# Order of SyncE's transfers and of one ScalarE step in a scan layer, and a relu split over two engines

## Chip, cores and metric

The kernel runs on one core of a Trainium2 chip. The metric is the device time of the whole kernel in microseconds (us). Before the change it is 9825.99 us, the median of 3 runs (9824.95 to 9838.23 us).

## What is computed

Two layers work on x, 16 images of 64x64 pixels with 96 channels. Layer 0 adds a convolution block (upsampling, two channel products with a polynomial between them, downsampling) and then a feed-forward block. Layer 1 adds a state-space scan and then the same kind of feed-forward block. The two blocks that the change touches, cut down:

```python
# feed-forward; q_mul rounds to 8-bit floats, q_acc to 16-bit floats
def _qlinear(x, W, b):
    y = q_acc(jnp.einsum('bsk,nk->bsn', q_mul(x), q_mul(W)))
    return q_acc(y + q_mul(b))
h = jax.nn.relu(_qlinear(x, W1, b1))
y = _qlinear(h, W2, b2)

# scan layer (the core of it)
delta = jax.nn.softplus(dt @ W_dt.T + b_dt)
dA = jnp.exp(delta[..., None] * A)
dBu = delta[..., None] * Bm[:, :, None, :] * xc[..., None]
def step(h, inp):
    dA_t, dBu_t, C_t = inp
    h = dA_t * h + dBu_t
    return h, jnp.einsum('bdn,bn->bd', h, C_t)
```

## The kernel before, in words

Four blocks run one after the other: `conv_layer`, `quantized_mlp` (first feed-forward), `mamba_layer` (the scan layer), `quantized_mlp` again. In each, every engine has an instruction list of its own, in an order written out by hand, and semaphores join the lists.

**Scan layer.** Two images at a time are cut into chunks of 512 pixels: COUNT = 64 chunks n. A chunk has N = 16 steps i, each for two of the 16 states of each of two images, and each step works on JB = 3 blocks of channels. While chunk n is scanned, the same lists prepare chunk n+1. In step i:
- VectorE (body at L1312): `inflow_of` (L1269) for step i+1, blocks 0 and 1; `scan` (L1285), three hardware scans of 512 columns. In steps 10, 11, 12 it puts `to_dx` (L1290) for chunk n+1 ahead of the third scan. In step 3 comes `to_gated` (L1296), in step 4 `to_result` (L1301), in step 6 `statistics` (L1254, L1259), ahead of the scan.
- ScalarE (body at L1458): `copy_b` (L1414) for step i+2, which puts a row of B into PSUM, and `decay_of` (L1425) for step i+1, three exponentials. These write the one set of PSUM banks that the scan reads, so the first two wait for the second scan of the step before, and the third for the third. Between them stand the parts of chunk n+1: `to_raw` (L1368), `silu_of_xc`, `silu_of_gate`, `to_dbc` (L1382), `to_v` (L1388, L1389), and the terms of softplus, `to_e` (L1393), `to_log` (L1398, L1399), `to_back` (L1404), then `to_delta` (L1408).
- GpSimd: `carry` (L1571), the product of the state with C (L1576), `inflow_of` for step i+2, block 2 (L1555), in this order.
- TensorE: `accumulate` (L1665) folds the products of a pair of steps; `project_in` (L1619, L1622), `project_out` (L1673), `project_dbc` (L1630), `skip` (L1658), `project_v` (L1639), and in steps 9, 10, 11 `sum_delta` (L1650), which adds the four softplus terms of one block. All the preparation shares one PSUM bank, so `sum_delta` of block 1 waits until both ScalarE and VectorE have read block 0.
- SyncE issues all transfers (body at L1195): rows of B (`load_b`, L1164) and of C (`load_c`, L1169), two DMAs each, into rings of 4 slots, and `spread_out` (L1177), four DMAs for each block of channels, which lay delta and delta*x out for the scan of chunk n+1. It waits at L1122 for the product of step i (`part_ready`), issues C for step i+4 and B for step i+5, and only then, in steps 10, 11, 12, the spread of block i-10, which waits for `delta_ready` and `dx_ready`. The next chunk's first `decay_of` and GpSimd's `inflow_of` wait for the spreads.

**Feed-forward.** 128 steps of 512 pixels, ring `tok` of U = 8 slots. In step g VectorE does `relu` of step g-1 (three `tensor_scalar`, L784, and the cast to 8 bits, L787), `normalize` for g+2 (L773, L775) and `statistics` for g+4 (L765). ScalarE does `root` (L814), three copies of the hidden sums to 16 bits (L822) with `quantize` (L827) between them, and `to_o16` of g-2 (L833). GpSimd does `aggregate` (L864 to L870) and `add` (L877, L880), which writes the result into the slot of `tok` that held the input. SyncE stores that slot, waits until the store of the step before has finished, and loads step g+7 (L713, L718). TensorE does four transposes (L905), three products (L911) and twelve (L918).

## Time and profile before

| | us |
|---|---|
| median of 3 runs | 9825.99 |
| the profiled execution, its own time | 9845.37 |
| its span, first to last instruction | 9843.2 |
| convolution layer, up to | 2475 |
| first feed-forward, its 128 casts | 2489.3 to 3031.5 |
| scan layer, first to last scan | 3149.5 to 9254.9 |
| second feed-forward, its 128 casts | 9293.3 to 9835.5 |
| VectorE busy | 7685.6 (78%) |
| TensorE busy | 7560.3 (77%) |
| GpSimd busy | 6224.4 (63%) |
| ScalarE busy | 5994.3 (61%) |
| mean granted clock of TensorE | 0.872 |

The profiled execution took 19.4 us longer than the median of the runs, 0.2%. Busy shares are averages over four blocks with different limits; the scan layer alone is 62% of the time, and it is read by its chunks, the feed-forward by its steps.

### The profile page before, as it was taken

Reading aid. Unit: us, or ns where it says so; the run is one execution under the profiler, and the core shown is the slowest. Engines: PE = TensorE matmul, PEld = TensorE weight load, DVE = VectorE, ACT = ScalarE, POOL = GpSimd, SP = SyncE. Lnnn points to the kernel's source line nnn. Section 1 sums busy time; section 2 is a strip of 40 time slices with the busy share of each in tenths; the row PEclk is TensorE's granted clock in tenths of the full one; section 3 lists DMA queues with packets and bytes.
Section 4 is the critical chain, followed back from the end, with each engine's and each line's share of the span. In section 5 each row is a group of like instructions: output and inputs, shape, how many; then the busy total and the mean of one; then the engine's idle time right before and its main releaser. Section 6 shows DMA issues by size and latency. Waiting matters only on the chain. (4 is left out here: it accounts for less than half of the span.)

```text
span 9843.2 us, 158806 instructions
## 1 busy us (share of the span) xinstructions
PE 7560.3 (77%) x38534; PEld 4012.6 (41%) x38534; DVE 7685.6 (78%) x10627; ACT 5994.3 (61%) x9862; POOL 6224.4 (63%) x5957
## 2 busy tenths in 40 slices
PE   7999999999565777777777777777777777777665
PEld 5777777777342232332323233232222223222244
DVE  4555555564895888888888888888888888888898
ACT  3544444444564666666666666666666666666465
POOL 0111111110784888888888888888888888888787
PEclk9999999999766888888888888888888888888666
DMA  2120221210322444444444444444444444444322
GB/s 40 33 39 14 38 39 27 38 26 13 92 93 76 130 126 134 124 137 129 130 134 126 135 124 136 131 128 135 127 135 125 134 133 127 136 125 133 97 92 89
DMA packets 759906, 979.87 MB, mean 100 GB/s; under 512 B 295737, under 2 KB 394810, under 8 KB 759450
## 3 DMA queue, kind: packets, MB, share of 16 engines
q1 hardware_dynamic: 759450, 975.39, 35.2%
q14 instruction: 365, 2.99, 0.1%
q8 instruction: 91, 1.49, 0.1%
HBM read 664.61 MB, written 109.05 MB: 79 GB/s over the span
## 5 line engine op out<-in xcount | busy, mean ns | idle before, releaser
L1285 DVE TENSOR_TENSOR_SCAN mamba_state<-mamba_ps,mamba_carry,mamba_inflow 128x512 f32<-128x512 f32 x3072 | 3732.2, 1265 | 170.1 <-ACT mamba_ps L1425 166.5
L1576 POOL TENSOR_TENSOR mamba_state<-mamba_state,mamba_c_all 128x1536 f32<-128x1536 f32 x1024 | 3522.9, 3440 | 188.2 <-POOL mamba_carry L1571 188.2
L1425 ACT ACTIVATE mamba_ps<-mamba_spread,mamba_a_neg 128x512 f32 (+1 forms) x3072 | 1976.4, 682 | 841.9 <-DVE mamba_state L1285 724.3
L1665 PE MATMUL mamba_ps<-mamba_state,mamba_fold 128*64 128x512 f32 x6144 | 1676.4, 645 | 87.2 <-POOL mamba_state L1576 87.2
L482 POOL COPY conv_staged<-conv_wide 64x240 f32 x640 | 285.3, 446 | 2109.9 <-PE conv_ps L506 1712.1
L1555 POOL TENSOR_TENSOR mamba_inflow<-mamba_spread,mamba_b_all 128x512 f32<-128x512 f32 x1024 | 1301.9, 1271 | 197.2 <-DMA mamba_spread<-mamba_raw 197.2
L1269 DVE TENSOR_TENSOR mamba_inflow<-mamba_spread,mamba_ps 128x1024 f32<-128x1024 f32 x1024 | 1250.3, 1221 | 156.7 <-DVE mamba_state L1285 50.0
L1619 PE MATMUL mamba_ps<-mamba_u_t,mamba_w_taps 96*64 96x512 f32 x2304 | 873.8, 719 | 364.2 <-ACT mamba_u_t L1361 213.1
L408 ACT ACTIVATE conv_slope<-conv_ps,conv_coef 128x500 f32<-128x500 f32 x960 | 730.2, 767 | 574.1 <-PE conv_ps L515 527.4
L283 DVE TENSOR_TENSOR conv_poly<-conv_ps,conv_slope 128x500 f32<-128x500 f32 x960 | 647.4, 678 | 537.2 <-ACT conv_slope L408 535.4
L1665 PEld LDWEIGHTS mamba_ps<-mamba_state,mamba_fold 128*64 128x64 f32 x6144 | 488.2, 145 | 1169.2 <-issue 918.4
L523 PEld LDWEIGHTS conv_ps<-conv_w_t,conv_poly 128*100 128x100 f32 x9600 | 883.9, 168 | 91.2 <-issue 77.0
L523 PE MATMUL conv_ps<-conv_w_t,conv_poly 128*100 128x96 f32 x9600 | 907.9, 253 | 0.0
L515 PE MATMUL conv_ps<-conv_fine,conv_w_t 97*128 97x500 f32 x1920 | 871.2, 590 | 18.1 <-DVE conv_fine L279 18.1
L1650 PE MATMUL mamba_ps<-mamba_raw,mamba_ident 128*128 128x512 f32 x768 | 522.4, 769 | 418.8 <-ACT mamba_back L1404 311.1
L1414 ACT COPY mamba_ps<-mamba_b_all 128x512 f32<-128x512 f32 x1024 | 607.4, 593 | 336.1 <-DMA mamba_b_all<-bc_rows 262.6
L822 ACT CAST mlp_h<-mlp_ps 128x512 f16<-128x512 f32 x768 | 423.3, 591 | 410.7 <-PE mlp_ps L911 410.7
L1571 POOL TENSOR_TENSOR mamba_carry<-mamba_state,mamba_ones 128x3 f32<-128x3 f32 x1024 | 199.0, 194 | 654.1 <-DVE mamba_state L1285 648.3
L1619 PEld LDWEIGHTS mamba_ps<-mamba_u_t,mamba_w_taps 96*64 96x64 f32 x2304 | 263.2, 162 | 835.4 <-issue 571.4
L905 PE MATMUL mlp_ps<-mlp_ident,mlp_normed 128*96 128x128 f32 x1024 | 223.7, 358 | 441.9 <-DVE mlp_normed L775 433.7
L515 PEld LDWEIGHTS conv_ps<-conv_fine,conv_w_t 97*128 97x128 f32 x1920 | 341.3, 191 | 323.0 <-issue 320.6
L1290 DVE TENSOR_TENSOR mamba_raw<-mamba_ps,mamba_xc 128x512 f32<-128x512 f32 x192 | 131.2, 683 | 428.5 <-ACT mamba_raw L1408 428.5
(127 smaller groups left out, 10941.0 us busy)
## 6 DMA issues: line engine op xcount, KB each, us to landing
mamba_b_all<-bc_rows SPq DMA_DIRECT2D x2048, 128.0 KB, 2.8
mamba_c_all<-bc_rows SPq DMA_DIRECT2D x2048, 128.0 KB, 2.9
mamba_spread<-mamba_raw SPq DMA_DIRECT2D x768, 256.0 KB, 4.0
mlp_tok<-x SPq DMA_DIRECT2D x256, 192.0 KB, 2.4
conv_raw<-in_x SPq DMA_DIRECT2D x16, 1536.0 KB, 16.0
conv_image<-in_x SPq DMA_DIRECT2D x32, 768.0 KB, 9.0
x<-conv_image SPq DMA_DIRECT2D x32, 768.0 KB, 7.4
x<-mlp_tok SPq DMA_DIRECT2D x128, 192.0 KB, 1.9
```

Source lines behind the costliest of these rows:

```text
L283: v.tensor_tensor(poly[:, odd, j, :], ps[:, 2 + j, 0:GN], slope[:, j, :], ALU.mult).then_inc(emptied[2 + j], 1)
L408: s_.activation(slope[:, j, :], ps[:, 2 + j, 0:GN], ACT.Identity, bias=coef[:, j, 1:2], scale=coef[:, j, 2:3]).then_inc(slope_ready, 1)
L515: t.matmul(ps[:, 2 + j, 0:GN], w1_t[:, j * 128:(j + 1) * 128], fine[:, odd, :], start=True, stop=True).then_inc(filled[2 + j], 1)
L523: ins = t.matmul(ps[0:GRID, 5 + odd, g * C:(g + 1) * C], poly[:, odd, j, g * GRID:(g + 1) * GRID], w2_t[:, j, :], start=j == 0, stop=j == ...
L1269: v.tensor_tensor(inflow[:, i % 2, 0:DVE_J, :], spread_of(n, i % 2, 1)[:, 0:DVE_J, :], ps[:, B_BANK, :].unsqueeze(1).to_broadcast([128, DV ...
L1285: v.tensor_tensor_scan(state[:, i % STATES, j, :], ps[:, DECAY_BANK + j, :], inflow[:, i % 2, j, :], start, ALU.mult, ALU.add).then_inc(st ...
L1414: s_.copy(ps[:, B_BANK, :], b_all[:, i % C_SLOTS, :]).then_inc(b_copied, 1)
L1425: ins = s_.activation(ps[:, DECAY_BANK + j, :], spread_of(n, i % 2, 0)[:, j, :], ACT.Exp, scale=a_neg[:, j, i // 2:i // 2 + 1])
L1555: g_.tensor_tensor(inflow[:, i % 2, DVE_J:JB, :].rearrange("p j t -> p (j t)"), spread_of(n, i % 2, 1)[:, DVE_J, :], b_all[:, i % C_SLOTS, :],
L1576: g_.tensor_tensor(state[:, i % STATES, :, :], state[:, i % STATES, :, :], c_all[:, i % C_SLOTS, :].unsqueeze(1).to_broadcast([128, JB, T] ...
L1619: ins = t.matmul(ps[rows, BANK_7, :], w_taps[:, tap, j * 64:(j + 1) * 64], u_t[:, b, tap:tap + T], start=tap == 0, stop=tap == TAPS - 1)
L1665: ins = t.matmul(ps[64 * b:64 * b + 64, j, :], fold[:], state[:, (pair * 2 + b) % STATES, j, :], start=False, stop=pair == N // 2 - 1)
```

## The change

In the feed-forward the third of the three relu instructions goes from VectorE to ScalarE, as the last operation of a step there, and `r_16` gets a second slot. GpSimd's last sum goes to a ring of its own, `result`, of 4 slots, so that a slot of `tok` is free when that sum is done; SyncE stores from that ring and loads step g+8 at once, without a wait for an earlier store. GpSimd now waits for the store of four steps before.

In the scan layer SyncE issues a step's spread first, then the row of B, on two waits of its own (`inflow_2_ready` and `b_copied` of step i+1, the two readers of the slot), then waits for `part_ready` and issues the row of C. The token load goes from step 15 to step 9. ScalarE does `to_back` of block 0 in step 8 in front of `to_e` of blocks 1 and 2, and not in step 9.

```diff
@@ -636,6 +637,7 @@
 
         ps = ctx.enter_context(nc.psum_tensor(f"{name}_ps", [128, 8, BANK], F32))
         tok = sb("tok", [128, U, PER, C])
+        result = sb("result", [128, R_SLOTS, PER, C])
         normed = sb("normed", [128, 2, PER, C])
         stats = sb("stats", [128, 2, PER, 6])
         rstds = ps[:, STAT_BANK, 0:2 * PER].rearrange("p (s i) -> p s i", s=2)
@@ -648,7 +650,7 @@
         stds = sb("stds", [128, 2, PER])
         x_q = sb("x_q", [C, 2, GROUP], E5M2)
         h_16 = sb("h_16", [128, 2, HB, GROUP], F16)
-        r_16 = sb("r_16", [128, HB, GROUP], F16)
+        r_16 = sb("r_16", [128, 2, HB, GROUP], F16)
         h_q = sb("h_q", [128, 2, HB, GROUP], E5M2)
         o_16 = sb("o_16", [128, 2, PER, C], F16)
         y_16 = sb("y_16", [128, 2, PER, C], F16)
@@ -668,7 +670,7 @@
         weights_loaded = sem("weights_loaded")
         weights_ready = sem("weights_ready")
         loaded = [sem(f"tokens{s}_loaded") for s in range(U)]
-        stored = [sem("even_stored"), sem("odd_stored")]
+        stored = [sem(f"result{s}_stored") for s in range(R_SLOTS)]
         stats_ready = sem("stats_ready")
         paired = sem("paired")
         moments_ready = sem("moments_ready")
@@ -715,7 +723,8 @@
             def store(q, k):
                 g, s = q * U + k, k % U
                 sp.wait_ge(result_ready, g + 1 + SEED)
-                sp.dma_start(out_g[bass.ds(g, 1)].rearrange("g p i c -> (g p) i c"), tok[:, s, :, :]).then_inc(stored[s % 2], 16)
+                sp.dma_start(out_g[bass.ds(g, 1)].rearrange("g p i c -> (g p) i c"), result[:, s % R_SLOTS, :, :]
+                             ).then_inc(stored[s % R_SLOTS], 16)
 
             def before():
                 for k in range(U):
@@ -724,22 +733,20 @@
             def body(q, k):
 
                 store(q, k)
-                sp.wait_ge(stored[(k - 1) % 2], (q * (U // 2) + (k + 1) // 2) * 16)
-                load(q, k + U - 1)
-
+                load(q, k + U)
+
+            for s in range(R_SLOTS):
+                sp.sem_inc(stored[s], 16)
             before()
-            store(0, 0)
             last = GROUPS - U
             turns = last // U
             with sp.Fori(0, turns) as q:
-                for k in range(1, U + 1):
+                for k in range(U):
                     body(q, k)
-            for k in range(1, 1 + last % U):
-                body(turns, k)
-            for g in range(last + 1, GROUPS):
+            for g in range(last, GROUPS):
                 store(0, g)
-            for s in range(2):
-                sp.wait_ge(stored[s], GROUPS // 2 * 16)
+            for s in range(R_SLOTS):
+                sp.wait_ge(stored[s], (GROUPS // R_SLOTS + 1) * 16)
 
         @block.vector
         def _(dve):
@@ -780,11 +787,12 @@
                 g, s = q * U + k, k % U
                 dve.wait_ge(h16_ready, (g + 1) * HB)
                 dve.wait_ge(hq_ready, g + SEED)
-                for j in range(HB):
-                    own.mark(v.tensor_scalar(r_16[:, j, :], h_16[:, s % 2, j, :], b1_q[:, j:j + 1], 0.0, ALU.add, ALU.max))
+                for j in range(HB - 1):
+                    own.mark(v.tensor_scalar(r_16[:, s % 2, j, :], h_16[:, s % 2, j, :], b1_q[:, j:j + 1], 0.0, ALU.add, ALU.max))
                 own.wait()
                 dve.wait_ge(o16_ready, g + 1)
-                v.tensor_copy(h_q[:, s % 2, :, :], r_16[:], saturate=False).then_inc(hq_ready, 1)
+                dve.wait_ge(r16_ready, g + 1)
+                v.tensor_copy(h_q[:, s % 2, :, :], r_16[:, s % 2, :, :], saturate=False).then_inc(hq_ready, 1)
 
             statistics(0, 0)
             statistics(0, 1)
@@ -821,6 +829,13 @@
                 act.wait_ge(hidden_ready, g * HB + j + 1)
                 s_.copy(h_16[:, k % 2, j, :], ps[:, H_BANK + j, :]).then_inc(h16_ready, 1)
 
+            def relu(q, k):
+
+                g, j = q * U + k, HB - 1
+                act.wait_ge(h16_ready, (g + 1) * HB)
+                s_.activation(r_16[:, k % 2, j, :], h_16[:, k % 2, j, :], ACT.Relu, bias=b1_q[:, j:j + 1]
+                              ).then_inc(r16_ready, 1)
+
             def quantize(q, k):
 
                 s = k % U
@@ -850,6 +866,8 @@
                     to_h16(q, k, 2)
                 if has(g, 2):
                     to_o16(q, k - 2)
+                if has(g, 0):
+                    relu(q, k)
 
             over_steps(act, step)
 
@@ -876,8 +894,10 @@
                 pool.wait_ge(result_ready, g + 1)
                 nc.gpsimd.tensor_tensor(y_16[:, s % 2, :, :], o_16[:, s % 2, :, :],
                                         b2_q[:].unsqueeze(1).to_broadcast([128, PER, C]), ALU.add).then_inc(y16_ready, 1)
+                pool.wait_ge(stored[s % R_SLOTS], (q * (U // R_SLOTS) + k // R_SLOTS + 1) * 16)
+                settle(pool)
                 pool.wait_ge(y16_ready, g + 1 + SEED)
-                nc.gpsimd.tensor_tensor(tok[:, s, :, :], tok[:, s, :, :], y_16[:, s % 2, :, :],
+                nc.gpsimd.tensor_tensor(result[:, s % R_SLOTS, :, :], tok[:, s, :, :], y_16[:, s % 2, :, :],
                                         ALU.add).then_inc(result_ready, 1)
 
             pool.sem_inc(result_ready, SEED)
@@ -1194,9 +1214,21 @@
 
             def body(n, first, last):
                 for i in range(N):
+                    ahead = i + C_SLOTS + 1
                     if i == N - C_SLOTS - 1 and not last:
                         sp.wait_ge(bc_stored, (n + 2) * 16)
                         settle(sp)
+                    if i in (10, 11, 12) and not last:
+                        spread_out(n + 1, i - 10)
+                    if ahead < N or not last:
+                        sp.wait_ge(inflow_2_ready, n * N + i + 2)
+                        settle(sp)
+                        sp.wait_ge(b_copied, n * N + i + 2)
+                        settle(sp)
+                        if ahead < N:
+                            load_b(n, ahead)
+                        else:
+                            load_b(n + 1, ahead - N)
                     if i < N - C_SLOTS or not last:
                         sp.wait_ge(part_ready, n * N + i + 1)
                         settle(sp)
@@ -1204,17 +1236,11 @@
                         load_c(n, i + C_SLOTS)
                     elif not last:
                         load_c(n + 1, i + C_SLOTS - N)
-                    if i < N - C_SLOTS - 1:
-                        load_b(n, i + C_SLOTS + 1)
-                    elif not last:
-                        load_b(n + 1, i + C_SLOTS + 1 - N)
                     if i == 5 and not last:
                         store_bc(n + 1)
-                    if i in (10, 11, 12) and not last:
-                        spread_out(n + 1, i - 10)
                     if i == 7 and not first:
                         store(n - 1)
-                    if i == 15 and not first and not (isinstance(n, int) and n + SLOTS - 1 >= COUNT):
+                    if i == 9 and not first and not (isinstance(n, int) and n + SLOTS - 1 >= COUNT):
                         sp.wait_ge(stored, n * 32)
                         sp.wait_ge(tokens_loaded, (n + SLOTS - 1) * 32)
                         load(n + SLOTS - 1)
@@ -1499,9 +1525,9 @@
                         if i == 7:
                             to_v(n + 1, 2)
                         if i == 8:
+                            to_back(n + 1, BLOCK_0, 1)
                             to_e(n + 1, BLOCKS_1_2, 2)
                         if i == 9:
-                            to_back(n + 1, BLOCK_0, 1)
                             to_back(n + 1, BLOCKS_1_2, 2)
                     if more:
                         if i == 9:
```

Left out are the declarations of the new semaphores and of `settle`, a semaphore increment that marks a wait as done, and ScalarE's wait for the weights ahead of the first step.

## Rows read from the trace of the kernel before

**Rows 1.** Windows of stages: us, then PE, PEld, DVE, ACT, POOL busy, PEclk, DMA share, GB/s

```profile
2489.28:3031.52 542.24, 333.81 (x2406) 226.93 (x2404) 493.57 (x1625) 332.88 (x758) 440.86 (x869) 0.70 0.29 89
3149.47:9254.88 6105.41, 4467.99 (x13808) 1769.29 (x13806) 5306.27 (x5465) 4130.87 (x6723) 5034.97 (x3502) 0.86 0.44 130
9293.34:9835.53 542.19, 339.91 (x2406) 229.68 (x2404) 494.73 (x1626) 332.38 (x758) 438.35 (x869) 0.68 0.28 89
```

**Rows 2.** Waits, scan layer: engine line <- releaser: us in total, times, longest

```profile
DVE mamba_raw L1290 <- ACT mamba_raw L1408: 360.0, 126, 5.6
...
ACT mamba_ps L1414 <- DMA mamba_b_all<-bc_rows: 262.6, 138, 4.4
...
DVE mamba_tok L1301 <- PE mamba_ps L1673: 114.4, 60, 2.2
...
ACT mamba_ps L1425 <- DMA mamba_spread<-mamba_raw: 109.8, 63, 2.1
...
ACT mamba_raw L1368 <- PE mamba_ps L1619: 39.3, 31, 1.5
```

**Rows 3.** Timeline of VectorE over one chunk: start, us, operation, count, idle before

```profile
6021.00 3.63 DVE L1285 TENSOR_TENSOR_SCAN mamba_state<-mamba_ps,mamba_carry,mamba_inflow 128x512 f32<-128x512 f32 x3 [1.60 <-ACT mamba_ps L1425]
...
6043.15 3.63 DVE L1285 TENSOR_TENSOR_SCAN mamba_state<-mamba_ps,mamba_carry,mamba_inflow 128x512 f32<-128x512 f32 x3 [0.72 <-ACT mamba_ps L1425]
...
6049.17 0.55 DVE L1301 TENSOR_TENSOR mamba_tok<-mamba_tok,mamba_ps 128x384 f32 x1 [1.94 <-PE mamba_ps L1673]
...
6063.17 3.63 DVE L1285 TENSOR_TENSOR_SCAN mamba_state<-mamba_ps,mamba_carry,mamba_inflow 128x512 f32<-128x512 f32 x3 [0.47 <-ACT mamba_ps L1425]
...
6077.95 2.46 DVE L1285 TENSOR_TENSOR_SCAN mamba_state<-mamba_ps,mamba_carry,mamba_inflow 128x512 f32<-128x512 f32 x2
6085.42 0.69 DVE L1290 TENSOR_TENSOR mamba_raw<-mamba_ps,mamba_xc 128x512 f32<-128x512 f32 x1 [5.01 <-ACT mamba_raw L1408]
```

**Rows 4.** Timeline of ScalarE in the same chunk

```profile
6039.95 0.59 ACT L1414 COPY mamba_ps<-mamba_b_all 128x512 f32<-128x512 f32 x1 [4.17 <-DMA mamba_b_all<-bc_rows]
...
6059.91 0.69 ACT L1388 ACTIVATE mamba_raw<-mamba_ps,mamba_b_dt 128x512 f32<-128x512 f32 x1 [2.79 <-PE mamba_ps L1639]
...
6072.49 1.04 ACT L1393 ACTIVATE mamba_raw<-mamba_logs 128x1024 f32<-128x1024 f32 x1
...
6077.69 1.56 ACT L1404 ACTIVATE mamba_back<-mamba_back 128x512 f32<-128x512 f32 x2
...
6084.63 0.59 ACT L1408 COPY mamba_raw<-mamba_ps 128x512 f32<-128x512 f32 x1 [4.49 <-PE mamba_ps L1650]
```

**Rows 5.** Timeline of TensorE in the same chunk

```profile
6050.73 2.79 PE L1630 MATMUL mamba_ps<-mamba_xc,mamba_w_x 128*76 x6 [1.71 <-ACT mamba_xc L1374]
...
6078.44 2.07 PE L1650 MATMUL mamba_ps<-mamba_raw,mamba_ident 128*128 128x512 f32 x2 [4.88 <-ACT mamba_back L1404]
```

**Rows 6.** Windows of TensorE's first and second sum of the chunk, columns as Rows 1

```profile
6078.44:6084.59 6.15, 6.15 (x8) 2.37 (x8) 1.97 (x2) 1.66 (x4) 5.02 (x8) 0.60 0.43 131
6086.26:6089.93 3.67, 3.67 (x10) 1.48 (x12) 3.54 (x4) 1.44 (x3) 2.37 (x2) 1.00 0.00 0
```

**Rows 7.** Timeline of SyncE's queue: first and third spread of the chunk

```profile
6094.15 3.54 SPq L1177 DMA_DIRECT2D mamba_spread<-mamba_raw  x4
...
6108.61 3.49 SPq L1177 DMA_DIRECT2D mamba_spread<-mamba_raw  x4
```

**Rows 8.** Groups of instructions, first feed-forward layer, 2520 to 3000 us

```profile
L784 DVE TENSOR_SCALAR mlp_r<-mlp_h,mlp_b_q 128x512 f16<-128x512 f16 x337 | 127.9, 433 | 0.2
...
L877 POOL TENSOR_TENSOR mlp_y<-mlp_o,mlp_b_q 128x384 f16<-128x384 f16 x113 | 103.4, 915 | 56.1 <-ACT mlp_o L833 55.5
...
L765 DVE BATCH_NORM_STATS2 mlp_stats<-mlp_tok 128x6 f32<-128x96 f32 x448 | 82.8, 248 | 35.3 <-DMA mlp_tok<-x 33.7
```

**Rows 9.** Group of ScalarE over the whole span: 128x512 with a bias column

```profile
L1389 ACT ACTIVATE mamba_logs<-mamba_ps,mamba_b_dt 128x512 f32<-128x512 f32 x192 | 130.7, 681 | 0.0
```

**Rows 10.** Timeline of VectorE in one feed-forward step

```profile
2868.97 1.52 DVE L784 TENSOR_SCALAR mlp_r<-mlp_h,mlp_b_q 128x512 f16<-128x512 f16 x3
```

More of the change, by code:

```diff
@@ L624, in quantized_mlp @@
     U = 8
+    R_SLOTS = 4
     SEED = 2
@@ L680, in quantized_mlp @@
         h16_ready = sem("h16_ready")
+        r16_ready = sem("r16_ready")
         hq_ready = sem("hq_ready")
@@ L685, in quantized_mlp @@
         result_ready = sem("result_ready")
+        settled = sem("settled")
         dve_own = sem("dve_own")
@@ L698, in over_steps, with settle @@
                 step(0, g, g)
+        def settle(eng):
+            eng.sem_inc(settled, 1)
         def has(g, lag):
@@ L834, in to_o16 @@
                         ).then_inc(o16_ready, 1)
+            act.wait_ge(weights_ready, 3)
             act.sem_inc(o16_ready, SEED)
```

## The prediction

> **What bounds the kernel now.** I read the windows of the stages first. The scan layer takes 6105.4 us for 64 chunks, 95.4 us each, and VectorE works 5306/64 = 82.9 us of each, GpSimd 5035/64 = 78.7 us, ScalarE 64.5 us [rows 1]. So VectorE is the nearest bound, but some 12.5 us of every chunk are not its work. A feed-forward takes 542.2 us from its first to its 128th cast, 4.27 us a step, and in a step VectorE works 493.6/128 = 3.86 us, GpSimd 3.44, ScalarE 2.60 [rows 1]. The change leaves the convolution alone.
>
> Next the waits of the scan layer, to see what fills the 12.5 us. VectorE waits for delta, in front of L1290, 360.0 us in all, 5.7 us a chunk; for the output product, in front of L1301, 114.4 us, 1.8 us a chunk; ScalarE waits for the spread 109.8 us in 63 waits, 1.7 us at each start of a chunk, and 262.6 us for rows of B, once up to 4.4 us [rows 2].
>
> Last, the timelines of one chunk, to see whose turn each wait is. VectorE has three long ones in it: 1.60 us in front of the first scan of the chunk, 1.94 us in front of the second result, 5.01 us in front of the first L1290 [rows 3]. On ScalarE, `to_delta` at 6084.63 had waited 4.49 us for TensorE, so ScalarE was free at 6080.14 [rows 4]. TensorE's sum had waited 4.88 us for `to_back`, so TensorE was free at 6073.56 [rows 5]. The longest wait of the chunk is thus an order of ScalarE's list: `to_back` of block 0 stands behind work that the first sum does not need.
>
> **The first softplus term sooner.** `to_back` of block 0 moves in front of `to_e`, which starts at 6072.49; the two `to_back` together take 1.56 us, and the one of 1024 columns among them is as long as `to_e`, 1.04, so block 0's takes 0.52 [rows 4]. Block 0's is then done at 6073.0 to 6073.1, before TensorE is free at 6073.56, so the sum starts 4.88 us earlier. It took 6.15 us [rows 6]; even at that it ends at 6079.7, before ScalarE is free at 6080.14, whose list is no longer and no shorter than before. `to_delta` takes 0.59, so delta is there at 6080.7. VectorE's first two scans end at 6077.95 + 2.46 = 6080.41 [rows 3]. The wait falls from 5.01 to 0.3 us. A price: everything of ScalarE between the two places is 0.52 us later, among it the exponentials of step 10, whose scan has no wait now and would get one of about 0.4. That does not add up with the 0.3, as both end at the same `to_delta`. Gain 4.65 us a chunk.
>
> **The spreads sooner.** Now the first is issued at 6094.15, though the first L1290 ended at 6086.1, since SyncE waits for the product of step 10 and issues C and B ahead of it; the third goes at 6108.61 and takes 3.49 us to issue [rows 7]. After the change each follows its own L1290, which come about 5.5 us apart (3.63 us of scans [rows 3], the inflow and one L1290). The third is issued at about 6098 or before, some 10 us sooner. That covers the 1.60 us of VectorE and the 1.7 of ScalarE [rows 2, 3] with 8 us to spare. What is late next is ScalarE's evacuation of TensorE's first input product (L1368 behind L1619): it waits already in 31 of the chunks, 39.3 us in all [rows 2], and ahead of it nothing will wait for the spread. I take 0.4 us back for it: gain 1.2 us, between 0.9 and 1.6.
>
> Each spread puts 3.5 us of issuing in front of SyncE's B and C of that step. Four slots give these rows some three steps, 15 us, so it is hidden. Should it not be, the wait is ScalarE's in front of L1414. The two extra waits for B are fulfilled ahead of `part_ready`, as GpSimd does L1555 of step i+1 before L1576 of step i, so nothing behind them in SyncE's list is held. The token load in step 9 stands 1 us in front of the first spread's issue, which waits for L1290 anyway: nothing.
>
> **B's rows sooner.** The row for step 5 comes first in a chunk instead of behind `part_ready` and C, and the wait of 4.17 us for it [rows 4] goes. Behind it are the 0.72 us in front of the scan of step 4 and, over TensorE's products, the 1.94 us in front of the second result [rows 3]. But the latter comes back. From the end of the second scan of step 4 (6043.15 + 2.42 = 6045.6) runs a chain that leaves VectorE's results aside: exponentials, silu with its table load, TensorE's L1630, L1658 and a fold, 9.14 us from 6050.73 to 6059.87, then ScalarE's L1388, which waits 2.79 us for it, and the exponentials, after which the scan of step 7 starts at 6063.17 [rows 3 to 5]. That is 17.6 us, of which VectorE works 15.2. So the 1.94 us turn into a longer wait of the scan of step 7. What is left is the 0.72, and not in each chunk: I take 0.3, between 0 and 0.7.
>
> Sum without anything lost: 4.65 + 1.2 + 0.3 = 6.15 us a chunk.
>
> **TensorE's clock.** TensorE gets more idle in one piece in two places. The first sum of this chunk came after 4.88 us of idleness and ran at a mean granted clock of 0.60, 6.15 us; the second came soon behind and ran at 1.00, 3.67 us: 2.5 us between the two levels, 1.2 and 2.4 GHz [rows 5, 6]. After the change the first sum follows a fold directly, and it is the second that comes after idleness: the first ends at 6077.2 to 6079.7, the second waits for L1290, until 6081.4. L1630 has 1.71 us of idleness before it [rows 5]; the products before it will end 3 to 4 us sooner, and so it will have about 5. Each place can lose 0 to 2.5 us; both lie on the path, with some 0.5 us to spare at the second sum. I take 1.4 for L1630's chain and 1.1 for the second sum, near the middle, because the idleness is like that of the row in one place and shorter in the other.
>
> The Trainium skill (TensorE: Matmul & The Clock Gate, Part 1) has the array fall to half rate after idleness and climb after sustained work. By that rule both places pay in full, and the chunk gains 1.65 us; if neither did, it would gain 6.15.
>
> Per chunk 6.15 - 2.5 = 3.65 us, times 63 chunks with a successor: **-230 us**.
>
> **Feed-forward.** VectorE waits 35.3 us for tokens in 112 steps, 0.31 us each; that goes, since the load is issued a step earlier while its slot is free. A relu is 127.9/112/3 = 0.38 us; taken off, VectorE needs 4.27 - 0.31 - 0.38 = 3.58 us a step [rows 8]. ScalarE gets one of at most 0.68 us (nearest row: 128x512 with a bias column [rows 9]) on its 2.60: 3.3. The cast waits for it only a step later. GpSimd waits 56.1/113 = 0.50 us a step for L833 [rows 8], so it fills 4.27 - 0.50 = 3.77 and is the next bound; its new wait and increment run beside L877 or cost up to 0.1. What keeps it from being reached is that VectorE's 16-bit instructions and GpSimd hold each other: three relus took 1.52 us in one step, against 0.43 for the mean one [rows 8, 10]. I take 3.92 us, between 3.77 and 4.2: 0.35 x 256 steps = **-90 us** (-18 to -128).
>
> **Sum.** The profiled execution took 9845.4 us; 9845.4 - 230 - 90 = 9525. It stood 19.4 us above the median of the runs, so 9506 us is forecast for the median.
>
> **Rivals.**
> - *The clock costs nothing* (22%). TensorE's other work keeps the level up. For it: L1630 itself ran fast, 2.79 us for 6, behind 1.71 us of idleness [rows 5]. Against: the row after 4.88 us. Then 63 x 6.15 = 387, with 90: 9349 us.
> - *The waits move* (11%). L1290 now waits in steps 11 and 12 for the second and third sum, which hang on the one bank and take turns with VectorE, and L1630's chain pays too: 1.5 us a chunk remains. 9845.4 - 95 - 90 - 19.4 = 9641 us. For it: 5.7 us a chunk in all against 5.01 in the first wait show that the later sums are nearly late already.
> - *The feed-forward gives little* (10%). GpSimd and VectorE take turns, and a relu less changes the turns only: 4.2 us a step, -18 us, so 9578 us. The Trainium skill (SBUF — State Buffer, "Who interferes with whom") calls it an exclusive lock for a whole instruction; the stretched relus agree.
> - *The change doesn't do what it says* (2%). The spreads are held by `dx_ready` and `to_back` by a late exponential: within 0.2% of now. Against: the free times above.
> - *Slower* (5%). In steps 5 and 6, L1630's chain takes 9.14 us, with matmuls as long as at 1.00 [rows 5, 6]. If the low level covers all of it, it takes up to 9.1 us more; less the 6.15 that are gained, and with 1.1 at the second sum, a chunk loses 4.1: 9845.4 + 258 - 90 - 19.4 = 9994 us. It decides from 6.5 us more in this chain, as the feed-forward's 90 us are 1.4 us a chunk. Against: the fold in it has no wait, so TensorE is busy and should climb.
>
> **How the numbers follow.** The forecast, 9506 us, has 50%, its own range 9420 to 9590. With the case of the free clock and with the one of moved waits the range is 9310 to 9640; the low end also takes B at 0.7, spreads at 1.6 and GpSimd's 3.77. 0.2%, 20 us, is about what a measurement of this kernel can tell from no change. Faster by more: 50 + 22 + 11 + 10 = 93%; within it 2%; slower 5%.
>
> **What would show it.** Right: L1290's first wait under 1 us; the wait of ScalarE and GpSimd for the spread gone, the third spread issued within 1 us of its L1290; ScalarE's wait in front of L1414 for B near zero; the result's wait gone, and the scan of step 7 waiting 2 us or more; chunks of 91 to 92.5 us; in the feed-forward no wait for tokens, and GpSimd idle under 0.2 us a step. Wrong: L1290's wait in steps 11 and 12 above 2 us each, a granted clock of 1.00 in both sums and L1630's chain, or a feed-forward step above 4.1 or below 3.7 us.

## The result, and the profile after

The changed kernel takes 9656.81 us, the median of 4 runs (9654.13 to 9657.36). Beside runs of the kernel before of 9827.65 us the ratio is 0.9824, with a 95% interval of 0.9809 to 0.984: 171 us faster. It lies above the stated range of 9310 to 9640 us, and the gain is about half of the 320 us that were forecast.

Windows of the three stages after, columns as in rows 1:

```profile
2476.09:2989.60 513.51, 334.59 (x2407) 226.69 (x2404) 502.54 (x1499) 407.57 (x886) 428.58 (x866) 0.70 0.30 94
3105.13:9095.18 5990.05, 4526.90 (x13810) 1748.99 (x13806) 5300.10 (x5465) 4122.53 (x6723) 5036.93 (x3502) 0.85 0.46 132
9132.95:9646.58 513.63, 334.79 (x2407) 226.99 (x2405) 500.95 (x1499) 407.45 (x886) 429.82 (x866) 0.70 0.30 94
```

The scan layer takes 5990.1 us in place of 6105.4, a feed-forward 513.5 in place of 542.2 [rows 1]: 115 + 57 = 172 us. VectorE's work in the scan layer is the same 5300 us; so only waits have gone, 1.83 us a chunk, where 3.65 were forecast. Which ones? The waits of the scan layer, columns as in rows 2:

```profile
DVE mamba_state L1311 <- ACT mamba_ps L1451: 335.2, 158, 5.4
PE mamba_ps L1676 <- DVE mamba_raw L1316: 283.4, 63, 4.5
...
PE mamba_ps L1656 <- ACT mamba_xc L1400: 236.0, 62, 4.1
...
DVE mamba_raw L1316 <- ACT mamba_raw L1434: 194.6, 126, 2.7
```

The reader is to see what is missing and what has grown. The waits for B's rows, for the spread and for the output product [rows 2] are gone. L1316, the old L1290, waits 194.6 us in place of 360.0. But VectorE's scans (L1311) wait 335.2 us for the exponentials. The groups of instructions over the whole run, before and after, put the two side by side:

```profile
L1285 DVE TENSOR_TENSOR_SCAN mamba_state<-mamba_ps,mamba_carry,mamba_inflow 128x512 f32<-128x512 f32 x3072 | 3732.2, 1265 | 170.1 <-ACT mamba_ps L1425 166.5 <-issue 0.9 <-DVE mamba_inflow L1269 0.7
```

```profile
L1311 DVE TENSOR_TENSOR_SCAN mamba_state<-mamba_ps,mamba_carry,mamba_inflow 128x512 f32<-128x512 f32 x3072 | 3733.9, 1266 | 340.4 <-ACT mamba_ps L1451 339.5 <-issue 0.9
```

And TensorE waits 236.0 us in front of L1656, the old L1630. VectorE's timeline over a chunk:

```profile
5982.47 0.69 DVE L1316 TENSOR_TENSOR mamba_raw<-mamba_ps,mamba_xc 128x512 f32<-128x512 f32 x1
...
5990.04 0.69 DVE L1316 TENSOR_TENSOR mamba_raw<-mamba_ps,mamba_xc 128x512 f32<-128x512 f32 x1 [1.97 <-ACT mamba_raw L1434]
...
5996.39 0.69 DVE L1316 TENSOR_TENSOR mamba_raw<-mamba_ps,mamba_xc 128x512 f32<-128x512 f32 x1 [0.76 <-ACT mamba_raw L1434]
...
6035.89 3.63 DVE L1311 TENSOR_TENSOR_SCAN mamba_state<-mamba_ps,mamba_carry,mamba_inflow 128x512 f32<-128x512 f32 x3
6039.43 0.99 DVE L1327 TENSOR_TENSOR mamba_tok<-mamba_tok,mamba_ps 128x384 f32 x2
...
6058.82 3.63 DVE L1311 TENSOR_TENSOR_SCAN mamba_state<-mamba_ps,mamba_carry,mamba_inflow 128x512 f32<-128x512 f32 x3 [5.35 <-ACT mamba_ps L1451]
...
6074.13 2.46 DVE L1311 TENSOR_TENSOR_SCAN mamba_state<-mamba_ps,mamba_carry,mamba_inflow 128x512 f32<-128x512 f32 x2 [0.54 <-ACT mamba_ps L1451]
```

The first L1316 of a chunk (5982.47) does not wait at all, against 5.01 us [rows 3]. The second waits 1.97, the third 0.76. The result behind the scan of step 4 (6039.43) has no wait. The scan of step 7 (6058.82) waits 5.35 us, against 0.47. From the second scan of step 4 (6035.89 + 2.42 = 6038.31) to that scan it is 20.5 us; it was 17.6. TensorE in the same stretch:

```profile
5983.31 2.05 PE L1676 MATMUL mamba_ps<-mamba_raw,mamba_ident 128*128 128x512 f32 x2 [4.51 <-DVE mamba_raw L1316]
5985.15 1.91 PE L1676 MATMUL mamba_ps<-mamba_logs,mamba_ident 128*128 128x512 f32 x2
...
6033.73 5.92 PE L1699 MATMUL mamba_ps<-mamba_w_out,mamba_state 128*128 128x192 f32 x24
6043.45 5.40 PE L1656 MATMUL mamba_ps<-mamba_xc,mamba_w_x 128*76 x6 [3.80 <-ACT mamba_xc L1400]
6048.64 3.10 PE L1684 MATMUL mamba_ps<-mamba_xc,mamba_d_diag 128*128 x6
```

L1656 takes 5.40 us behind 3.80 us of idleness, against 2.79 behind 1.71 [rows 5]; L1684 takes 3.10, where its twin before (L1658) took 2.74. Those are the 2.9 us by which the chain got longer in this chunk. The granted clock (the column behind the busy times, 1.00 for the full 2.4 GHz and 0.50 for 1.2) shows why. First the old L1630, then, after the change, L1656 and the second and third sum:

```profile
6050.73:6053.40 2.67, 2.67 (x7) 1.02 (x8) 2.67 (x4) 2.49 (x3) 1.18 (x1) 1.00 0.29 84
```

```profile
6043.45:6048.64 5.19, 5.19 (x6) 1.67 (x7) 4.92 (x20) 4.81 (x6) 4.60 (x4) 0.50 0.27 101
...
5983.31:5989.20 5.89, 5.89 (x8) 2.32 (x8) 4.63 (x4) 1.94 (x4) 5.16 (x9) 0.61 0.64 178
5991.93:5995.63 3.70, 3.70 (x10) 1.43 (x8) 3.58 (x3) 2.63 (x6) 3.45 (x2) 1.00 0.66 180
```

Over all chunks, before and after, by the groups of instructions:

```profile
L1630 PE MATMUL mamba_ps<-mamba_xc,mamba_w_x 128*76 x366 | 175.2, 616 | 109.7 <-ACT mamba_xc L1374 109.7
```

```profile
L1656 PE MATMUL mamba_ps<-mamba_xc,mamba_w_x 128*76 x366 | 293.4, 967 | 232.9 <-ACT mamba_xc L1400 232.9
```

A matmul took 967 ns in place of 616; with six of each, and L1684's 622 against 593, that is 2.3 us a chunk. This is an average of two cases: behind the same 3.8 us of idleness L1656 takes 5.40 us in one chunk and 4.2 in the next, in turns, and the scan of step 7 waits 5.36 and 3.85 us, 4.6 on average. The second sum (5983.31, eight matmuls to 5989.2) comes behind 4.51 us of idleness and takes 6 us, as the first one did before [rows 6].

In the feed-forward, groups of instructions of the first block from 2520 to 2980 us:

```profile
L791 DVE TENSOR_SCALAR mlp_r<-mlp_h,mlp_b_q 128x512 f16<-128x512 f16 x227 | 156.1, 728 | 0.0
...
L895 POOL TENSOR_TENSOR mlp_y<-mlp_o,mlp_b_q 128x384 f16<-128x384 f16 x113 | 103.7, 918 | 44.5 <-ACT mlp_o L848 42.3
...
L772 DVE BATCH_NORM_STATS2 mlp_stats<-mlp_tok 128x6 f32<-128x96 f32 x448 | 82.1, 247 | 0.0
```

The wait for tokens (L772, 35.3 us before [rows 8]) is gone. But two relus (L791) keep VectorE busy for 156.1 us in 113 steps, 1.38 us a step, where three took 1.14. VectorE is busy for 502.5 us in the block, where it was 493.6 with a relu more in each step [rows 1]. One step of VectorE, and what GpSimd does beside it:

```profile
2803.53 1.67 DVE L791 TENSOR_SCALAR mlp_r<-mlp_h,mlp_b_q 128x512 f16<-128x512 f16 x2
```

```profile
2803.15 0.92 POOL L895 TENSOR_TENSOR mlp_y<-mlp_o,mlp_b_q 128x384 f16<-128x384 f16 x1 [0.80 <-ACT mlp_o L848]
2804.14 0.91 POOL L900 TENSOR_TENSOR mlp_result<-mlp_tok,mlp_y 128x384 f32<-128x384 f32 x1
```

The two relus take 1.67 us; the first ends 0.15 us behind GpSimd's L895 and the second 0.15 us behind L900. Between 2520 and 2960 us all 141 relus that took over 0.6 us end like that, shortly behind an instruction of GpSimd (0.15 us in the median). The 36 that had none of its two sums (L895, L900) beside them took 0.34 us each.

### The profile page after: what moved, and what is told of

Its sections match the earlier page's. It is cut to its first block and busy times, and to the rows that moved or that the text cites. A ratio compares the mean times of both kernels' runs of the same rounds, so it can differ in the third digit from the quotient of the medians.

```text
span 9654.6 us, 161394 instructions
## 1 busy us (share of the span) xinstructions
PE 7598.1 (79%) x38534; PEld 3976.5 (41%) x38534; DVE 7692.3 (80%) x10371; ACT 6139.3 (64%) x10118; POOL 6212.5 (64%) x5957
## 5 line engine op out<-in xcount | busy, mean ns | idle before, releaser
L1311 DVE TENSOR_TENSOR_SCAN mamba_state<-mamba_ps,mamba_carry,mamba_inflow 128x512 f32<-128x512 f32 x3072 | 3733.9, 1266 | 340.4 <-ACT mamba_ps L1451 339.5
L1691 PE MATMUL mamba_ps<-mamba_state,mamba_fold 128*64 128x512 f32 x6144 | 1630.4, 630 | 102.3 <-POOL mamba_state L1602 102.0
L830 ACT CAST mlp_h<-mlp_ps 128x512 f16<-128x512 f32 x768 | 423.3, 590 | 214.1 <-PE mlp_ps L931 212.9
L1656 PE MATMUL mamba_ps<-mamba_xc,mamba_w_x 128*76 (+1 forms) x384 | 308.3, 968 | 247.7 <-ACT mamba_xc L1400 247.7
```

The source lines that it names most:

```text
L1311: v.tensor_tensor_scan(state[:, i % STATES, j, :], ps[:, DECAY_BANK + j, :], inflow[:, i % 2, j, :], start, ALU.mult, ALU.add).then_inc(st ...
L1691: ins = t.matmul(ps[64 * b:64 * b + 64, j, :], fold[:], state[:, (pair * 2 + b) % STATES, j, :], start=False, stop=pair == N // 2 - 1)
```

## The experiments

Each time is the median of 4 to 11 runs, and each ratio is to runs of the kernel before that were made beside them. "The change" is the kernel above, 9657 us, 0.9824.

**The two halves.** `ff_only` has both feed-forward blocks of the change and the old scan layer, `scan_only` the reverse.

> Both feed-forward blocks as after the change, the scan layer as before it. The two traces give 542.2 us and 513.5 us for 127 steps of one block, so both theories that put the time where the traces show it expect 57 us less than before, a ratio of 0.9942. Rival: the scan layer's other end times and the feed-forward hang together (the load of the next layer), then it is off from 57 us by more than 15.

> The scan layer as after the change, both feed-forward blocks as before it. From the traces (6105.4 and 5990.1 us between first and last scan) 115 us less than before, a ratio of 0.988. With ff_only the two should add up to the whole gain of 171 us within 15 us; if they don't, a part depends on the other.

Measured: 9775.4 us, ratio 0.9942 (0.9929 to 0.9956), and 9714.0 us, 0.9884 (0.9869 to 0.9899). 57 and 114 us by the ratios add up to the whole.

**Feed-forward.** `ring_only` leaves the relus with VectorE, `relu_only` leaves loads and stores as before:

```diff
 # ring_only, against the change
-                for j in range(HB - 1):
+                for j in range(HB):
...
-                if has(g, 0):
-                    relu(q, k)
```

> Feed-forward with the ring of results and the load a step earlier, but all three relus on VectorE; scan layer as before. Theory A (the wait for tokens was on VectorE's path, 0.31 us of each step): 4.27 falls to 4.0 us a step, about 60 to 75 us less, that is all that the change gained in this block. Theory B (the turns that VectorE and GpSimd take set the step, and the wait for tokens was only where the slack lay): under 25 us less.

> Feed-forward with the third relu on ScalarE, loads and stores as before; scan layer as before. Theory A (a relu costs VectorE 0.3 to 0.4 us of every step): 70 to 95 us less than before. Theory B (VectorE's remaining relus get stretched by GpSimd's sums by as much, 727 ns each in place of 433): under 25 us less.

Measured: 9812.5 us, 0.9986 (0.9977 to 0.9995), and 9794.6 us, 0.9966 (0.9954 to 0.9978). So 14 and 33 us. The first is what its theory B expected (under 25 us), the second lies between its two, nearer to B. Neither the wait for tokens (0.31 us a step) nor the relu (0.38) was worth its own size. `relu_two` gives ScalarE a second relu (`for j in range(1, HB)` there, `range(HB - 2)` on VectorE, and a wait for two increments):

> Feed-forward of the change with two relus on ScalarE and one on VectorE, scan layer as before; to be compared with ff_only. Theory A (VectorE is the bound and its relus are held by GpSimd's two sums): one instruction less to be held, a step of 4.04 falls to 3.7 to 3.85, 50 to 85 us less than ff_only. Theory B (the turns decide, the remaining relu is held for as long as the two were): within 20 us of ff_only. Theory C (ScalarE, 407.6 us busy in 127 steps = 3.2, with 0.75 more and its wait for TensorE of 0.8, becomes the bound): a step of 4.1 or more, slower than ff_only.

Measured: 9731.8 us, 0.9903 (0.9888 to 0.9918), 44 us less than `ff_only`; a step takes 3.84 us. Groups of instructions, first block:

```profile
L796 DVE CAST mlp_h_q<-mlp_r 128x1536 fp8e5<-128x1536 f16 x114 | 160.7, 1410 | 27.3 <-ACT mlp_r L838 25.2 <-DVE mlp_r L791 2.1
L838 ACT ACTIVATE mlp_r<-mlp_h,mlp_b_q 128x512 f16<-128x512 f16 x230 | 159.7, 772 | 0.0
...
L897 POOL TENSOR_TENSOR mlp_y<-mlp_o,mlp_b_q 128x384 f16<-128x384 f16 x115 | 105.5, 918 | 24.9 <-ACT mlp_o L850 20.2
```

The cast (L796) now takes 1410 ns in place of 995, with GpSimd's sums beside it, and it waits 25.2 us for ScalarE's relus (L838, 772 ns, above the 681 of the nearest row [rows 9]). Theory A has the direction, and the step is in its range (3.7 to 3.85); the gain is just below its 50 to 85 us. What held the relus now seems to hold the cast: between 2520 and 2960 us no cast of `ff_only` had L895 or L900 beside it, here each has their twin beside it, and none takes less than 1.32 us.

**Is it the clock?** `fill_dbc` and `fill_sum` put useless work into TensorE's two gaps:

```diff
+            def keep_busy(count, start):
+                for _ in range(count):
+                    t.matmul(ps[:, 2, :], nil[:], w_out[:].rearrange("p j c -> p (j c)")[:, 0:T], start=start, stop=start)
...
                         project_out(n - 1, 1)
+                        keep_busy(4, True)
...
                         sum_delta(n + 1, i - 9)
+                        if i == 9:
+                            keep_busy(4, False)
```

The first insertion is `fill_dbc`, the second `fill_sum`; `nil` is a tile of zeros.

> The changed kernel with four useless products of 128x512 on TensorE in the gap in front of L1656 (project_dbc), into a bank that is written anew afterwards. Theory A (the gap costs because the granted clock is low behind it, L1656 5.40 us in place of 2.79): L1656 back at 2.8 us, the wait in front of the scan of step 7 falls from 5.4 to 2.5 us, some 2 to 3 us a chunk, 125 to 190 us less than the 9657 of the change. Theory B (the chain is as long by its order alone): no gain, or a loss of up to 3 us a chunk, as useless work stands in front.

> The changed kernel with four useless products on TensorE in the gap between the first and the second sum of the softplus terms, with zero weights, so that the sums in the bank stay. Theory A (clock): the second sum falls from 6.3 to 3.7 us, the wait in front of L1316 in step 11 from 2.0 to 2.7 us to under 0.5, 2 to 2.5 us a chunk, 125 to 160 us less than the change. Theory B (order): nothing gained.

Measured: 9555.1 us, 0.9724 (0.9711 to 0.9737), and 9502.0 us, 0.9669 (0.9656 to 0.9682): 98 and 152 us less than the change by the ratios, for work that computes nothing. Groups of `fill_dbc`, then of `fill_sum`:

```profile
L1313 DVE TENSOR_TENSOR_SCAN mamba_state<-mamba_ps,mamba_carry,mamba_inflow 128x512 f32<-128x512 f32 x3072 | 3734.0, 1266 | 212.9 <-ACT mamba_ps L1453 211.9 <-issue 0.9
...
L1658 PE MATMUL mamba_ps<-mamba_xc,mamba_w_x 128*76 x366 | 170.4, 601 | 22.6 <-ACT mamba_xc L1402 22.6
```

```profile
L1313 DVE TENSOR_TENSOR_SCAN mamba_state<-mamba_ps,mamba_carry,mamba_inflow 128x512 f32<-128x512 f32 x3072 | 3733.7, 1266 | 347.7 <-ACT mamba_ps L1453 343.2 <-DVE mamba_inflow L1297 2.4 <-issue 0.9
...
L1318 DVE TENSOR_TENSOR mamba_raw<-mamba_ps,mamba_xc 128x512 f32<-128x512 f32 x192 | 131.1, 683 | 104.9 <-ACT mamba_raw L1436 104.9
```

L1658 (`project_dbc`) is at 601 ns, where the change has 967, and the scans' wait falls from 340 us to 212.9. In `fill_sum` the wait of L1318 falls over the whole run from 260.4 us to 104.9, of which some 70 us are waited once, ahead of the first chunk; inside the chunks none is longer than 0.5 us. The second sum takes 3.6 us there. Theory A holds for both, but `fill_dbc` gained less than its range. The wait of 5.4 us that I started from is that of every second chunk; the average fell from 4.6 to 2.4 us, and L1318 waits for the later sums 0.3 us a chunk longer. With useless work in the gap the order of the chain is unchanged, so the two show that the gaps cost by the level behind them.

**Filling the gap with work that is due.** `skip_first` swaps two calls:

```diff
                     if i == 5:
+                        skip(n)
                         if not last:
                             project_dbc(n + 1)
-                        skip(n)
                         accumulate(n, 0)
```

> The changed kernel with skip (L1684) in front of project_dbc (L1656) on TensorE in step 5. Both theories expect a gain, and of different size. Theory A (clock and order): skip, 2.74 us, fills the gap, so L1656 runs at 2.8 us too; the chain to the scan of step 7 is 2.7 + 3 us shorter, and its wait of 4.6 us on average is gone: 4 to 4.6 us a chunk, 250 to 290 us less than the change. Theory B (order alone): 2.7 us a chunk, 170 us.

> skip_first and fill_sum together. Theory A: both gains add up, 6 to 7 us a chunk, 380 to 440 us less than the change, if VectorE's own work (5300 us in 64 chunks, 82.8 us each) and GpSimd's 78.7 us leave room: a chunk of 87 us. Rival: GpSimd becomes the bound, its product chain follows each scan by 5.0 us a step; then the chunk stays above 89 us.

> skip_fill with two relus on ScalarE in both feed-forward blocks. The parts don't touch each other, so 9227 us less the 44 us of relu_two against ff_only: 9175 to 9190 us, a ratio of 0.934. If it is above 9200, they do.

Measured: `skip_first` 9344.2 us, 0.9508 (0.9495 to 0.9521), 313 us less than the change; with `fill_sum` (`skip_fill`) 9226.7 us, 0.9391 (0.9378 to 0.9403); and with two relus on ScalarE (`skip_fill_two`) 9178.5 us, 0.9336 (0.9323 to 0.9348), the fastest, and in its range. Groups of `skip_first`:

```profile
L1311 DVE TENSOR_TENSOR_SCAN mamba_state<-mamba_ps,mamba_carry,mamba_inflow 128x512 f32<-128x512 f32 x3072 | 3733.5, 1266 | 43.6 <-ACT mamba_ps L1451 42.6 <-issue 0.9
...
L1656 PE MATMUL mamba_ps<-mamba_xc,mamba_w_x 128*76 x366 | 170.4, 601 | 0.0
```

The scans wait 43.6 us in all. The gain is above theory A's range; where the rest comes from is open. `skip_fill` came to 430 us, inside its own: a chunk takes 87.0 us, so GpSimd isn't the bound yet.

**The parts of the scan change.** `back_only` is the kernel before with the moved `to_back` alone, `sp_only` the kernel before with SyncE's order alone, `spread_late` the change with the spreads behind B and C.

> The kernel before with to_back of block 0 in step 8, nothing else. Theory: the wait of 5.0 us in front of L1290 in step 10 goes to 0; of it the second and third sum give back 2.5 to 3 us, as the second sum now runs behind a gap of TensorE at the low granted clock. So 1.5 to 2.5 us a chunk, 95 to 155 us less than before, a ratio of 0.984 to 0.990. Rival (the forecast's): 4.65 - 1.1 = 3.5 us a chunk, 220 us less.

> The kernel before with SyncE's new order alone (spreads first, rows of B sooner, token load in step 9). Theory: the spread's 1.5 us and the B row's 0.3 us a chunk are gained, and the longer gap in front of L1630 gives 1.5 to 3 us back: between 0.3 us less and 1.5 us more a chunk, -20 to +90 us against before. Rival (the forecast's, 1.2 + 0.3 - 1.4): no difference, within 20 us. A second rival, that the gap costs nothing here: 95 us less.

> The changed kernel with the spreads issued behind the step's rows of B and C again. Theory: the wait of ScalarE and VectorE at a chunk's start comes back, 1 to 1.5 us a chunk, 60 to 95 us more than the change, or less if the first input product of TensorE (L1645, which ScalarE waits 2.3 us for at that place) already covers it: then under 30 us.

Measured: 9615.7 us, 0.9783 (0.9770 to 0.9797), a gain of 215 us, nearly twice that of the whole scan change; 9822.9 us, 0.9991 (0.9982 to 1.0); and 9659.1 us, 0.9822 (0.9809 to 0.9836). My theory for `back_only` (95 to 155 us) missed it by far, and the rival, from the forecast's own terms, had 220 us. That was luck: the later sums wait as long as in the change (L1290 255.6 us over the whole run, L1316 260.4), so the full price of the second gap was paid, and the moved `to_back` took the wait for the spreads along, which the forecast had given to SyncE's order. ScalarE's wait for them, from 3200 to 8600 us, was 98.8 us before the change; in `back_only` it is:

```profile
ACT mamba_ps L1425 <- DMA mamba_spread<-mamba_raw: 20.0, 33, 1.3
```

So the order of the spreads is worth nothing beside the moved `to_back`, and something in SyncE's order takes back 100 us. The parts alone gain 215 and 8 us, together 114: they do not add up. To find the cause:

> The changed kernel with the rows of B behind part_ready and the row of C again, the spreads still first. Theory: it is B's earlier row that gives back what to_back gained, by the longer gap of TensorE in front of L1656: back to the gap of the kernel before, L1656 at 2.8 to 3 us, a wait of 1 us in front of the scan of step 7 and 1.7 us in front of the result; 70 to 110 us less than the 9657 of the change. Rival: the token load's place in step 9 or the extra waits of SyncE cost; then within 20 us of the change.

> The changed kernel with the whole of SyncE's order in the scan layer as before it. If back_only's and ff_only's gains add up (215 and 52 to 57 us), 9555 to 9570 us, some 90 us less than the change. Together with b_late it tells what the early spreads are worth when B is late: no difference of more than 20 us is expected, as spread_late showed none.

Measured: `b_late` (rows of B behind C again) 9659.9 us, 0.9828 (0.9815 to 0.9841), so B's place isn't it, though ScalarE waits 108.5 us for rows of B there between 3200 and 8600 us and not at all in the change; `back_ff` (SyncE's whole old order) 9607.5 us, 0.9769 (0.9755 to 0.9782), 50 us less than the change, though 90 were expected. `back_tok` is `back_only` with one line more:

```diff
-                    if i == 15 and not first and not (isinstance(n, int) and n + SLOTS - 1 >= COUNT):
+                    if i == 9 and not first and not (isinstance(n, int) and n + SLOTS - 1 >= COUNT):
```

> back_only with the token load of SyncE in step 9 in place of 15, nothing else. In the traces SyncE's loop branch took 2.9 us before the change and 0.23 us after it, also in b_late and sp_only; this asks whether the token load's place does it. Theory: it does; the row of B for step 5 is then in time, TensorE's output product ends sooner, its gap in front of L1630 grows from about 1.7 to 3.5 us or more, and L1630 runs at the low clock: 50 to 110 us more than back_only's 9616. Rival: the branch stays at 2.9 us, and the time within 20 us of back_only.

Measured: 9713.7 us, 0.9886 (0.9871 to 0.9901): 98 us lost by a load that is issued earlier, and the time of `scan_only`. Groups of `back_only`, then of `back_tok`:

```profile
L1285 DVE TENSOR_TENSOR_SCAN mamba_state<-mamba_ps,mamba_carry,mamba_inflow 128x512 f32<-128x512 f32 x3072 | 3731.7, 1265 | 137.5 <-ACT mamba_ps L1425 130.5 <-DVE mamba_inflow L1269 4.1 <-issue 0.9
...
L1630 PE MATMUL mamba_ps<-mamba_xc,mamba_w_x 128*76 x366 | 186.9, 651 | 119.1 <-ACT mamba_xc L1374 119.1
```

```profile
L1285 DVE TENSOR_TENSOR_SCAN mamba_state<-mamba_ps,mamba_carry,mamba_inflow 128x512 f32<-128x512 f32 x3072 | 3734.0, 1266 | 342.0 <-ACT mamba_ps L1425 340.1 <-issue 0.9 <-DVE mamba_inflow L1269 0.7
...
L1630 PE MATMUL mamba_ps<-mamba_xc,mamba_w_x 128*76 x366 | 291.3, 962 | 244.1 <-ACT mamba_xc L1374 244.1
```

TensorE's idleness in front of L1630 grows from 119.1 to 244.1 us, L1630 from 651 to 962 ns, and the scans' wait from 137.5 to 342.0 us. SyncE's pause behind its loop branch stayed at 2.8 us, so that part of the theory fell. The load does not stand any more between the last step's B and the next chunk's first rows, and ScalarE's wait for B is shorter, here from 3200 to 8600 us in `back_only`, then in `back_tok`:

```profile
ACT mamba_ps L1414 <- DMA mamba_b_all<-bc_rows: 178.4, 58, 4.0
```

```profile
ACT mamba_ps L1414 <- DMA mamba_b_all<-bc_rows: 60.8, 57, 2.2
```

So the output product comes sooner, and the gap behind it is longer.

> skip_fill_two with SyncE's order of the scan layer as before the change. Theory: with TensorE's gaps filled, a late row of B has no gap to shorten any more and only costs: the wait of ScalarE in front of its copy of B's row, up to 4 us a chunk, comes on the path in part: 20 to 130 us more than the 9178 of skip_fill_two. Rival: the order of SyncE is worth nothing, within 15 us.

Measured: 9490.1 us, 0.9658 (0.9645 to 0.9671), 312 us more than `skip_fill_two`: more than twice the expected loss. In its waits from 3200 to 8600 us ScalarE stands 248 us for B and 118 for the spread, and GpSimd 239 us for the spread; in `skip_fill_two` ScalarE stands 76 us for B, and nobody for the spread. The new order of SyncE costs some 50 us with the gaps open (`back_ff` against the change) and is worth over 300 with them filled.

## Why the prediction was wrong

- **The first softplus term.** Right, and a little better: its wait fell from 5.01 us to none. The exponentials of step 10 are late by 0.53 us (0.4 was forecast).
- **The spreads.** Their wait went, but not by their order: `spread_late` has the change's time, and `back_only`, with the old order, has lost most of the wait. With the first sum sooner, L1316 and so the spreads come sooner in any order. The term of 1.2 us was earned, by the moved `to_back` and not by the step for which it was counted.
- **B's rows.** The outcome was as forecast: B's wait and the result's went, and the scan of step 7 got the wait. The cause was not: with B behind C again (`b_late`) the result's wait stays away and the time is the same.
- **The token load.** The prediction put its move to step 9 at nothing, and looked only at what it now stands in front of, not at what stood behind it in step 15. `back_tok` shows that it does by itself what was given to B's rows: the result's wait goes, from 104.0 us to none, the gap of TensorE opens, and beside the moved `to_back` that costs 98 us. The token load alone was not put back in the change, so there its share is argued.
- **TensorE's clock.** This is the step that failed, by its size: the term of 2.5 us a chunk. I took 1.4 and 1.1 us a chunk, "near the middle". It was 2.3 us on L1630's chain and, with L1316 waiting 194.6/63 = 3.1 us in steps 11 and 12 where 5.7 - 5.0 = 0.7 had been [rows 2, 3], 2.4 on the later sums: 4.7 in place of 2.5. 6.15 - 4.7, and 0.35 more for the first wait, is 1.8, the measured 1.83. "Both places pay in full" was what I had worked out from the Trainium skill's rule (TensorE: Matmul & The Clock Gate, Part 1); its 1.65 us a chunk are near what was measured, though L1656's chain pays in full in every second chunk only. The trace had said so too: the only long gap ahead of a sum was followed by the low level [rows 5, 6], and I had put 1.71 us of idleness against it, which is no gap of that kind. Nearer rows for L1630's gap stood in the same chunk, in `project_in`: ten matmuls of L1619 behind 2.43 and behind 3.39 us of idleness, at a granted clock of 1.00 and of 0.50.

```profile
6026.21 2.85 PE L1619 MATMUL mamba_ps<-mamba_u_t,mamba_w_taps 96*64 96x512 f32 x10 [2.43 <-ACT mamba_raw L1368]
...
6110.74 5.41 PE L1619 MATMUL mamba_ps<-mamba_u_t,mamba_w_taps 96*64 96x512 f32 x10 [3.39 <-ACT mamba_u_t L1361]
```

Ahead of the second stood another 6.16 us of idleness and 1.09 of work, so the gap alone does not set the price. The rival "the waits move", to which the prediction gave 11%, had the right place, 1.5 us a chunk and 9641 us, the nearest to the measured time.
- **Feed-forward.** 4.04 us a step, not 3.92, 57 us and not 90. The term that failed is VectorE's own need of 3.58 us: it is busy for 502.5/127 = 3.96 us a step. The sum took a relu off at its mean, while a relu's length is mostly set by GpSimd's sums. The Trainium skill describes a lock on a shared port pair, held for a whole instruction (SBUF — State Buffer, "Who interferes with whom"). The trace agrees with it: relus of 0.34 us without a sum beside them reach 1.07 us with one, and end right behind it. No run here has the relus without GpSimd's sums, so this cause is read from the trace and not tested. I took 3.92 with a floor of GpSimd in mind that was never reached; it is still idle for 44.5 us in front of L895, 42.3 of them for L848. ScalarE's relu took 747 ns, not the 0.68 us at most that were put down, but the cast waits for it only 3.9 us in the whole run.

## What to carry to other kernels

Price a gap of TensorE by the matmuls behind it: two gaps of 3.8 and 4.5 us a chunk cost 4.7 us, nearly the longest wait that the change removed. Look at what is behind a transfer that is moved, and not only at what it is put in front of. When a preparation is moved sooner, look at which engine now idles ahead of its next work, and put due work there, as `skip_first` does for 313 us. Test the parts alone: a part of the change that was worth 215 us was half undone by one that looked free. Then test them together too: SyncE's order cost 50 us with the gaps open and was worth over 300 with them filled.

## What was not expected of the hardware

- An earlier transfer of tokens cost 98 us (`back_tok`) through three engines: SyncE, ScalarE, TensorE's clock.
- Useless matmuls made the kernel faster by 98 and 152 us.
- With SyncE's whole new order the pause from its loop branch to its next instruction takes 0.23 us in the change's trace, the median of 60; in the kernel before, in `back_tok` and in `back_ff` it takes 2.8 to 2.9, and the instruction queue moves 365 packets in place of 73. Which line does that was not found; `spread_late`, `b_late` and `sp_only` have the short pause. Nor was it settled why `back_ff` gained 8 us over `back_only` and not 57; in its scan layer, the same instructions as in `back_only`, ScalarE waits longer for B, 226 us against 178 from 3200 to 8600 us.
- Kernels with different orders have the same period. From the first scan of one chunk to that of the next it is, as a mean of 58 chunks, 95.57 us before the change and 95.58 in `sp_only`; 92.16 in `back_only` and `fill_dbc`; and 93.86 or 93.87 in the change, `scan_only`, `back_tok`, `b_late` and `spread_late`. So an equal time, as that of `spread_late` or `b_late`, need not mean that an edit is worth nothing by itself: a small saving or a small wait may leave the period where it is. Why the periods coincide was not tested.
